# Attention scores as 64-row matmuls of two heads, three products each, without copies of k

### What does this kernel compute?

```python
xn = _group_norm(xf, gn_w, gn_b)
qkv = jnp.einsum('oc,bcl->bol', w_qkv, xn) + b_qkv[None, :, None]
q, k, v = (qkv[:, :ch], qkv[:, ch:2 * ch], qkv[:, 2 * ch:])
weight = jnp.einsum('bct,bcs->bts', q * scale, k * scale)
weight = jax.nn.softmax(weight.astype(jnp.float32), axis=1).astype(weight.dtype)
a = jnp.einsum('bts,bcs->bct', weight, v)
h = jnp.einsum('oc,bcl->bol', w_proj, a) + b_proj[None, :, None]
return (xf + h).reshape(B, C, Hs, Ws)
```

### What does the change do?

The q and k tiles stay in the layout in which their projection leaves them: 128 partitions, head 0 in rows 0 to 63, head 1 in rows 64 to 127, HI and LO side by side in the free dimension. A score tile is made by twelve 64-row matmuls, the heads alternating, three products for each half of the columns. One semaphore now tells that both heads' scores are there; the next unit's scores wait for both exponentials. The copies of k are gone, kk is double-buffered by pair, and an evacuation of a q/k tile is one instruction over 128 partitions on ACT and on DVE where it was two over 64. The filled-in matmuls now come after the scores of both heads.

```diff
--- before.py
+++ after.py
...
         kk = place("kk", 96, [P, 2, 2, L], F32R)
         qq = place("qq", 112, [P, 2, 2, L], F32R)
+        qk_side = {"K": kk, "Q": qq}
         t_split = place("t_split", 96, [P, 2, CH, L], F32R)
         v_sb = place("v_sb", 128, [P, SC, C])
...
         ready = {k: sem(f"{k}_tile_ready") for k in ("QK", "V", "W")}
         evacuated = {k: sem(f"{k}_tile_evacuated") for k in ("QK", "V", "W")}
         qk_tile_hi = sem("qk_tile_hi")
-        scores_ready, max_ready, exp_done = ([sem(f"{n}{h}") for h in range(2)] for n in (
-            "scores_ready", "max_ready", "exp_done"))
+        scores_ready = [sem("scores_ready")]
+        max_ready, exp_done = ([sem(f"{n}{h}") for h in range(2)] for n in ("max_ready", "exp_done"))
         inv_ready, vs_ready, pv_done, a_raw, a_hi, a_done = (sem(n) for n in (
             "inv_ready", "vs_ready", "pv_done", "a_raw", "a_hi", "a_done"))
         a_last = sem("a_last")
...
         @block.sync
         def _(sp):
-            def copy_k(pair, half):
-                sp.wait_ge(evacuated["QK"], tile_count(("K", pair, half))[1])
-                c = cols(half)
-                sp.dma_start(kk[64:128, 0, :, c].bitcast(F32), kk[0:64, 0, :, c].bitcast(F32)).then_inc(k_copied[half], 16)
-                sp.dma_start(kk[0:64, 1, :, c].bitcast(F32), kk[64:128, 1, :, c].bitcast(F32)).then_inc(k_copied[half], 16)
             for i in range(CH):
                 for half in range(2):
                     sp.dma_start(x_in[:, i, cols(half)], x[:, i, cols(half)]).then_inc(x_loaded[i][half], 16)
...
                 if CH - 1 in chunks and 2 in passes:
                     mm.then_inc(ready[tile_count(t)[0]], 1)
-            def scores(k, h):
+            def scores(k):
                 pair, s = k // SC, k % SC
-                if s == 0 and h == 0:
-                    pe.wait_ge(evacuated["QK"], tile_count(("Q", pair, 1))[1])
-                if s % 4 == 0 and h == 0:
-                    pe.wait_ge(k_copied[s // 4], 32 * (pair + 1))
+                if s % 4 == 0:
+                    pe.wait_ge(evacuated["QK"], max(tile_count(("Q", pair, 1))[1], tile_count(("K", pair, s // 4))[1]))
                 if k > 0:
-                    pe.wait_ge(exp_done[h], k)
+                    for h in range(2):
+                        pe.wait_ge(exp_done[h], k)
                 for half in range(2):
-                    for part in (HI, LO):
-                        mm = pe.matmul(s_ps[h][:, cols(half)], kk[:, h, part, s * P:(s + 1) * P], qq[:, pair % 2, h, cols(half)],
-                                       start=(part == HI), stop=(part == LO))
-                mm.then_inc(scores_ready[h], 1)
+                    for n, (a, m) in enumerate(SPLITS):
+                        for h in range(2):
+                            rows = slice(HD * h, HD * (h + 1))
+                            mm = pe.matmul(s_ps[h][:, cols(half)], kk[rows, pair % 2, a, s * P:(s + 1) * P],
+                                           qq[rows, pair % 2, m, cols(half)], start=(n == 0), stop=(n == len(SPLITS) - 1))
+                mm.then_inc(scores_ready[0], 1)
             def values(k):
                 pair, s = k // SC, k % SC
...
             for k in range(UNITS):
                 fill = FILL.get(k, [])
-                scores(k, 0)
+                scores(k)
                 for t, chunks in fill[:1]:
                     fill_tile(t, chunks)
                 if k in EARLY_H:
                     projection(0, [EARLY_H[k]])
-                scores(k, 1)
                 if k > 0:
                     values(k - 1)
                 for t, chunks in fill[1:]:
...
                 n = QK_ORDER.index(t)
                 act.wait_ge(ready["QK"], n + 1)
                 ps = tile_ps[FILL_BANK[t]]
-                if kind == "K":
-                    if pair > 0:
-                        act.wait_ge(scores_ready[1], SC * (pair - 1) + 4 * (half + 1))
-                    dst = [kk[64 * h:64 * h + 64, h, HI, cols(half)] for h in range(2)]
-                    add = [bias0[64 * h:64 * h + 64, BK, pair:pair + 1] for h in range(2)]
-                else:
-                    if pair > 1:
-                        act.wait_ge(scores_ready[1], SC * (pair - 1))
-                    dst = [qq[64 * h:64 * h + 64, pair % 2, h, cols(half)] for h in range(2)]
-                    add = [bq_scaled[64 * h:64 * h + 64, pair:pair + 1] for h in range(2)]
-                for h in range(2):
-                    ins = nc.scalar.activation(dst[h], ps[64 * h:64 * h + 64, :], ACT.Identity, bias=add[h])
-                ins.then_inc(qk_tile_hi, 1)
+                if pair > 1:
+                    act.wait_ge(scores_ready[-1], SC * (pair - 1))
+                add = bias0[:, BK, pair:pair + 1] if kind == "K" else bq_scaled[:, pair:pair + 1]
+                nc.scalar.activation(qk_side[kind][:, pair % 2, HI, cols(half)], ps, ACT.Identity, bias=add).then_inc(qk_tile_hi, 1)
             def attention_hi(pair):
                 act.wait_ge(pv_done, SC * (pair + 1))
...
                 kind, pair, half = t
                 dve.wait_ge(qk_tile_hi, QK_ORDER.index(t) + 1)
                 ps = tile_ps[FILL_BANK[t]]
-                for h in range(2):
-                    rows, other = slice(64 * h, 64 * h + 64), slice(64 - 64 * h, 128 - 64 * h)
-                    if kind == "K":
-                        hi, dst, add = kk[rows, h, HI, cols(half)], kk[rows, h, LO, cols(half)], bias0[rows, BK, pair:pair + 1]
-                    else:
-                        hi, dst = qq[rows, pair % 2, h, cols(half)], qq[other, pair % 2, h, cols(half)]
-                        add = bq_scaled[rows, pair:pair + 1]
-                    ins = nc.vector.scalar_tensor_tensor(out=dst, in0=ps[rows, :], scalar=add, in1=hi.bitcast(F32),
-                                                         op0=ALU.add, op1=ALU.subtract)
-                ins.then_inc(evacuated["QK"], 1)
+                side = qk_side[kind]
+                add = bias0[:, BK, pair:pair + 1] if kind == "K" else bq_scaled[:, pair:pair + 1]
+                nc.vector.scalar_tensor_tensor(out=side[:, pair % 2, LO, cols(half)], in0=ps, scalar=add,
+                                               in1=side[:, pair % 2, HI, cols(half)].bitcast(F32), op0=ALU.add, op1=ALU.subtract)\
+                    .then_inc(evacuated["QK"], 1)
             def v_tile(t):
                 s = t[1]
...
                         qk_tile(t)
             def maximum(k, h):
-                dve.wait_ge(scores_ready[h], k + 1)
+                dve.wait_ge(scores_ready[0], k + 1)
                 nc.vector.tensor_reduce(neg_max[:, k % 2, h:h + 1], s_ps[h][:, :], AX_X, ALU.max, negate=True)\
                     .then_inc(max_ready[h], 1)
```

More of the change, by code:

```diff
@@ L256, in program @@
         wq_loaded, wffn_loaded, wo_loaded = sem("wq_loaded"), sem("wffn_loaded"), sem("wo_loaded")
-        k_copied = [sem(f"k_copied{h}") for h in range(2)]
         const_made, stats_done, gn_chain, gn_tile = sem("const_made"), sem("stats_done"), sem("gn_chain"), sem("gn_tile")
@@ L336, in _ @@
             sp.dma_start(raw_p[:, :, :], w_proj).then_inc(wp_loaded, 16)
-            copy_k(0, 0)
-            copy_k(0, 1)
             sp.wait_ge(ready["V"], SC)
@@ L342, in _ @@
             sp.dma_start(nf4_scale[:, :, :], scales).then_inc(nf4_scale_loaded, 16)
-            copy_k(1, 0)
-            copy_k(1, 1)
             sp.wait_ge(ready["QK"], 8)
             sp.dma_start(wkv_raw[:, :, :], w_kv).then_inc(wkv_loaded, 16)
-            for pair in range(2, PAIRS):
-                for half in range(2):
-                    copy_k(pair, half)
             sp.wait_ge(ready["QK"], 16)
```

### Where does the old version spend its time?

The page is one execution under the profiler, slowest core; times in us unless marked ns, Lnnn a source line. Parts: engine busy times, 40 slices in busy tenths (PEclk is TensorE's granted clock), DMA queues, the critical chain, the costliest instruction groups (busy, mean ns, idle before and its releaser), DMA issues.

```text
span 396.3 us, 4568 instructions; the slowest of 8 cores (389.9 to 396.3 us)
## 1 busy us (share of the span) xinstructions
PE 358.6 (90%) x1612; PEld 245.1 (62%) x1612; DVE 292.5 (74%) x419; ACT 167.8 (42%) x274; POOL 182.1 (46%) x153
## 2 busy tenths in 40 slices
PE   0396999999999989999989999989599999999896
PEld 0374766655555545455534467867487878887676
DVE  3595355488888898888899929788688353679875
ACT  1193333475666536664654744522043332124210
POOL 0164000014776866676676797947240130056440
PEclk9999899999999999999999999999699999999999
DMA  7927000320160202020170010500002000000023
GB/s 159 329 96 200 13 1 2 108 54 0 39 228 2 53 0 54 2 54 0 26 240 1 2 53 1 212 2 1 0 2 106 2 2 0 0 2 0 0 81 132
DMA packets 8086, 22.34 MB, mean 56 GB/s; under 512 B 1280, under 2 KB 1792, under 8 KB 7168
## 3 DMA queue, kind: packets, MB, share of 16 engines
q1 hardware_dynamic: 8064, 22.05, 18.1%
HBM read 15.76 MB, written 2.10 MB: 45 GB/s over the span
## 4 chain that ended last, share of the span: by engine, by line
PE 34%; issue 27%; POOL 24%; DVE 7%; DMA 3%; SPq 1%; ACT 1%; POOLq 0%; DVEq 0%
POOL nf_w L1323 17%; PE fill L384 14%; PE scores L384 11%; DMA raw_qk<-in_w_qk 3%; PE pv_ps L452 2%; POOL total L1355 2%; PE scores L436 2%; DVE vec_split L1050 1%; POOL a_sb L1295 1%; POOL wp L1327 1%; POOL vs L1311 1%; POOL wkv L1300 1%; DVE centred_t L1041 1%; PE pv_ps L570 1%; SPq L322 1%
## 5 line engine op out<-in xcount | busy, mean ns | idle before, releaser
L773 ACT ACTIVATE probs<-scores,neg_max 128x1024 f32<-128x1024 f32 x64 | 71.4, 1116 | 87.3 <-DVE neg_max L916 87.0
L916 DVE TENSOR_REDUCE neg_max<-scores 128x1 f32<-128x1024 f32 x64 | 76.2, 1214 | 17.2 <-PE scores L436 16.6
L436 PE MATMUL scores<-qq,kk 128*128 128x512 f32 x256 | 73.5, 410 | 3.0 <-DMA kk<-kk 2.2
L1323 POOL TENSOR_TENSOR nf_w<-nf_w,nf_pick 128x512 f32<-128x512 f32 x60 | 76.1, 1293 | 0.0
L436 PEld LDWEIGHTS scores<-qq,kk 128*128 128x128 f32 x256 | 45.3, 188 | 36.8 <-ACT probs L773 15.5
L452 PE MATMUL pv_ps<-probs,vs 128*64 128x512 f32 x256 | 62.0, 605 | 5.0 <-POOL vs L1311 4.5
L1311 POOL TENSOR_TENSOR vs<-v_sb,inv_sum 128x128 f32<-128x128 f32 x32 | 12.8, 400 | 95.5 <-DVE inv_sum L1007 95.5
L384 PE MATMUL fill<-xn,wqk 128*128 128x512 f32 x168 | 44.2, 404 | 2.2 <-ACT xn L758 2.2
L929 DVE TENSOR_SCALAR nf_pick<-nf_q 128x512 f32<-128x512 int32 x60 | 39.6, 707 | 0.3
L384 PEld LDWEIGHTS fill<-xn,wqk 128*128 128x128 f32 x168 | 32.6, 195 | 10.9 <-issue 3.3
L452 PEld LDWEIGHTS pv_ps<-probs,vs 128*64 128x64 f32 x256 | 15.5, 136 | 35.5 <-issue 23.9
(11 more groups left out here) (173 smaller groups left out, 565.6 us busy)
## 6 DMA issues: line engine op xcount, KB each, us to landing
kk<-kk SPq DMA_DIRECT2D x16, 256.0 KB, 3.7
x_in<-in_x SPq DMA_DIRECT2D x8, 256.0 KB, 6.8
raw_qk<-in_w_qk SPq DMA_DIRECT2D x4, 512.0 KB, 13.1
wkv_raw<-in_w_kv SPq DMA_DIRECT2D x1, 2048.0 KB, 10.5
x_res<-in_x SPq DMA_DIRECT2D x4, 512.0 KB, 6.5
out<-tok SPq DMA_DIRECT2D x7, 256.0 KB, 2.0
raw_v<-in_w_v SPq DMA_DIRECT2D x1, 1024.0 KB, 12.2
raw_p<-in_w_proj SPq DMA_DIRECT2D x1, 1024.0 KB, 7.8
```

What stands on the lines that cost most here:

```text
L436: mm = pe.matmul(s_ps[h][:, cols(half)], kk[:, h, part, s * P:(s + 1) * P], qq[:, pair % 2, h, cols(half)], start=(part == HI), stop=(part ...
L773: nc.scalar.activation(probs[:, k % 2, h, :], s_ps[h][:, :], ACT.Exp, bias=neg_max[:, k % 2, h:h + 1], accum_out=row_sum[:, k % 2, h:h + 1 ...
L916: nc.vector.tensor_reduce(neg_max[:, k % 2, h:h + 1], s_ps[h][:, :], AX_X, ALU.max, negate=True)\
L1323: nc.gpsimd.tensor_tensor(part, part, nf4_pick[:, add % 4, :], ALU.add).then_inc(nf4_added, 1)
```

### How long did it take before?

| | |
|---|---|
| time, median of 3 runs | 396.25 us (396.05 to 397.04) |
| span of the profiled execution, slowest core | 396.3 us (cores 389.9 to 396.3) |
| PE busy | 358.6 us (90%) |
| DVE busy | 292.5 us (74%) |
| ACT busy | 167.8 us (42%) |
| POOL busy | 182.1 us (46%) |
| score matmuls (L436), first and last start | 39.8 and 225.9 us |
| mean granted TensorE clock of this core | 0.987 |

### What did the forecast say?

Before, PE bounds a unit with DVE close behind; after, scores, maxima and one exponential in sequence. Units about +15 us, first five -2.5, kk copy -2.2: net +10, 406 us, range 392 to 426.

### What happened to the run time?

New time over old: 1.0037, so close to no change.

Over 16 runs each, the changed kernel takes 398.82 us (median; 398.07 to 414.49) beside 397.05 us for the kernel before (394.77 to 399.08). The ratio is 1.0037, with a 95% interval of 1.0019 to 1.0054: slower, by about 1.5 us. One run of the changed kernel, 414.49 us, in which two cores show a granted clock of 0.92 and took 412 and 413 us, is left out of the ratio.

What follows compares the result with a forecast made beforehand.

Steps and rivals of the forecast that it cites:

- nine units (6th to 14th): Attention units ahead of 131 us: 5.3 us before, an estimate; the ring adds 0.7 us each.
- thirteen units: Attention units in 131 to 205 us: 5.7 us each before; the ring adds 0.3 us each.
- last five units: Attention units in 205 to 232 us: about 4.7 us each before; the ring adds 0.9 us each.
- first five units: Four first attention units, filled with 24 matmuls each, and the fifth: each saves 0.5 us, -2.5 us together.
- slowest core up to its first scores: Ahead of the scores, the wait for the first kk copy goes away: -2.2 us.
- The ring: Attention unit: scores 1.7, both maxima 2.33, one exponential with read-out 1.3, handoffs 0.3 us; 5.6 us, nothing running ahead.
- The delay by the tile: Where a q/k tile ends, ACT evacuates it between the exponentials; the second comes 0.8 us later, the unit takes 6.4.
- What the ring costs: Attention units: 5.6 us, every second one 6.4 with a tile; 13 units +0.3, 9 +0.7, 5 +0.9, about +15 us.
- PE's saving where PE binds: Scores in the first five units: twelve matmuls cost 1.7 us where eight cost 2.3; 0.5 us saved per unit.
- the case for a gain, 380 us: Maxima and exponentials fit beside PE work, so 0.6 us a unit over 27 units comes out; faster had chance 0.19.
- The row halves overlap: Score matmuls on rows 0-63 and 64-127 overlap: twelve cost six slots of 0.25 us behind a 0.2 load, 1.7 us.
- The path with 445 us: If the score matmuls' row halves do not overlap, twelve slots make each unit 1.5 us longer; no separate chance given.

### Why was the prediction right or wrong?

The forecast was 406 us, 10 us slower (range 392 to 426). It came out slower, by 1.5 to 1.8 us. The way was right and the size was not.

The main cause of the outcome: the changed kernel makes both heads' scores in one block and starts the next block only when both exponentials are done, so each unit from the sixth on is a ring of scores 1.67 us, two maxima 2.36, the second exponential with its read-out 1.2 and the handoffs 0.2, 5.41 to 5.44 us together, and 5.98 where a q/k tile's evacuation stands between the exponentials. On cores whose clock did not fall, the stretch from the first scores to the last values product grows by it from 189.7 to 195.1 us, +5.4; with maxima over half the columns in both kernels the same stretch is 183.1 and 182.6 us, and the loss is gone. Against that, the slowest core of the profiled runs comes to its first scores 3.8 us earlier and no longer loses 1.6 us to a low clock behind them. The two nearly cancel.

The step of the prediction that failed is the length of the ring, and by it what a unit costs. All the terms, with what the profiled runs show (units counted from values product to values product, core 2 before and core 6 after, the fastest of each):

| term | forecast | measured |
|---|---|---|
| nine units (6th to 14th) | 5.3 to 6.0 us each, +6.3 | 5.35 to 5.67, +2.9 |
| thirteen units | 5.7 to 6.0, +3.9 | 5.64 to 5.56, -1.1 |
| last five units | 4.7 to 5.6, +4.5 | 4.57 to 5.32, +3.7 |
| first five units | -2.5 | -0.2 |
| slowest core up to its first scores | -2.2 | -3.8 |
| falls of the clock behind them | none | -1.6 (before) and +1.0 (after) |
| behind the attention | none | -0.3 |
| sum (of the unrounded terms) | +10 | +0.7 |

Point by point:

- **The ring.** The prediction said that nothing runs ahead any more, as each head has one score buffer, so that a unit takes 5.6 us, and 6.4 with a tile. The ring is there: evacuating the tile behind the second exponential, with no work removed, brought the changed kernel from 398.8 to 395.1 us. Both terms were mis-sized: 5.44 and 5.98 us. The delay by the tile was put at 0.8 us and is 0.57, and the exponential with its read-out and the handoffs at 1.6 us, where they take 1.4.
- **What the ring costs.** The prediction let every second unit have a tile and took 6.0 us as the mean of 22 units and 5.6 of the last five. Only ten of these 27 have one, none of the last seven, and the measured means are 5.67, 5.56 and 5.32 us: some 10 us less in all, as much as the whole forecast loss. The terms of before were close. What a unit pays is the ring's length less what it took before: units bound by PE at 5.3 us pay 0.3 each, light ones at the end pay more, and eight in the middle go from 46.1 to 45.6 us and pay nothing, as they took 5.8 us each already (DVE was busy 40.2 of the 46.1 us and waited for scores once, for 0.8 us).
- **PE's saving where PE binds.** The prediction took 0.5 us off each of the first five units. In the units with 24 fill matmuls the period is 9.37 and 9.39 us before and 9.37 and 9.39 after. In such a unit of before, core 1, the eight score matmuls hold PE for 0.91 and 1.00 us, start to start; after, core 0, the twelve hold it for 1.59. That is 0.32 less. But the fills take longer. The timelines of PE, before and then after, each with the line of the weight loads (PEld) of its first fill behind it:

```profile
58.17 1.07 PE L436 MATMUL scores<-qq,kk 128*128 128x512 f32 x4
59.08 2.88 PE L384 MATMUL fill<-wv,xn 128*128 128x512 f32 x12
61.80 1.07 PE L436 MATMUL scores<-qq,kk 128*128 128x512 f32 x4
...
64.66 3.06 PE L384 MATMUL fill<-wv,xn 128*128 128x512 f32 x12
67.56 1.07 PE L436 MATMUL scores<-qq,kk 128*128 128x512 f32 x4
```

```profile
58.85 2.68 PEld L384 LDWEIGHTS fill<-wv,xn 128*128 128x128 f32 x12
```

```profile
52.60 1.66 PE L423 MATMUL scores<-qq,kk 64*128 64x512 f32 x12
54.19 3.01 PE L370 MATMUL fill<-wv,xn 128*128 128x512 f32 x12
57.13 1.94 PE L439 MATMUL pv_ps<-probs,vs 128*64 128x512 f32 x8
59.00 3.06 PE L370 MATMUL fill<-wv,xn 128*128 128x512 f32 x12
61.98 1.20 PE L423 MATMUL scores<-qq,kk 64*128 64x512 f32 x8
```

```profile
54.19 2.59 PEld L370 LDWEIGHTS fill<-wv,xn 128*128 128x128 f32 x12 [0.36 <-issue]
```

  From its start to the next group's, a fill of twelve takes 2.72 us between two 128-row groups of scores and 2.94 behind 64-row scores; the second fill of the unit, behind the values product, takes 2.90 us ahead of 128-row scores and 2.98 ahead of 64-row ones. So 0.30 of the 0.32 us are given back. The weight loads show where: between groups of one shape the fill's first load starts at 58.85 us, 0.23 ahead of its first matmul (59.08), and behind 64-row scores PEld idles 0.36 us and the load starts with the matmul, at 54.19. Such changes of shape are two in a unit before and four after. The Trainium skill, TensorEngine Tiling (Array Packing), Key Properties, says that a change of the tiling mode drains TensorE. The rows agree with that, but no run here took the change of shape away alone, so that it is the reason is argued and not shown. I had taken the saving of 0.6 us from busy time (73.5 us for 256), which counts each group's tail beside the matmuls that follow it. The same error stood in the case for a gain, 380 us: there was no such sum to be had.
- **The row halves overlap.** Right: 384 records of 411 ns in 54.0 us, and twelve score matmuls take 1.59 to 1.67 us where 1.7 was forecast. The path with 445 us did not come.
- **The front.** The prediction gave -2.2 us, the wait for the first copy of k. Up to the first scores the slowest cores of the profiled runs differ by 3.8 us. 1.6 of them are the start of the first product, which waits for input and lies between 18.4 and 20.9 us on the cores before and between 18.1 and 18.8 after; no part of the change bears on it, and with the maxima over half the columns one core of the changed kernel starts at 20.7 us, so these 1.6 us are luck. 2.2 are the copy's wait and what lies about it. Behind them comes a term that the prediction had at nothing: PE had idled 2.2 us on core 1 of before, and the granted clock then stood at 0.72 in the mean of 40 to 46 us, and at 0.50, the lower of its two levels (1.2 GHz), from 41 to 44. In windows of core 1, before:

```profile
38.00:40.00 2.00, 0.22 (x1) 0.25 (x2) 0.35 (x1) 0.00 (x0) 0.00 (x0) 1.00 1.03 230
40.00:46.00 6.00, 6.00 (x20) 4.77 (x20) 1.23 (x1) 1.21 (x2) 0.00 (x0) 0.72 0.04 10
```

  Twelve fill matmuls took 4.51 us there and 2.90 on core 2, which had not waited. Core 3 waited 2.0 us, its clock fell too (0.76 in 40 to 46 us), and its span is 395.0 us, with a second fall at 205 us; cores 6 and 7 waited 1.6 and 1.1 us, their clock stayed at 1.00, and their spans are 391.7 and 391.6. With the copies issued ahead of the 1 MB load, and nothing else changed, the kernel before takes 393.65 us, 3.6 less. That the wait existed was read; that on two cores it was long and followed by the low clock, and that these two set the time, was not looked at. The spans of the cores said so: 389.9 to 396.3 us before, 394.8 to 397.0 after. Where there was little to win at the front the change costs more than in the time: the median spans of the two dies go from 393.3 and 391.7 to 396.4 and 395.5 us, +3.1 and +3.8, and the fastest core from 389.9 to 394.8.

### What carries over to other kernels?

Before merging two staggered chains into one block, write the ring for each buffer (producer, each consumer in turn, producer again) and compare it with the period of every kind of unit, not with the mean: the ring costs nothing where the unit was already as long (5.8 us here), 0.3 us where PE bound it at 5.3, and most in the light units. An operation put between two links of such a ring, here an evacuation between two exponentials, belongs behind the second. And where the metric is the slowest core, ask first why that core is slower than the others: here the order of two transfers gave 3.6 us in the kernel before, more than anything in the change.

### What did the runs show of the hardware?

- DVE's nf4 step, the same instruction on the same data, took 707 ns in the mean (39.6 us for 60) before and 493 ns (26.8 us) after, with a median of 427 and 418 ns: single ones took up to 1.52 us before. Three of them took 2.71 us beside two operations of POOL (from 177.02 us) and 1.09 us in the changed kernel while POOL idled (184.56 to 185.65 us). The Trainium skill, SBUF — State Buffer, Who interferes with whom, says that DVE in a two-port mode and GpSimd exclude each other from a shared pair of ports; the rows agree in that the longest (1.52 us beside 0.42) is 1.1 us longer, somewhat less than one POOL add (1.29 us). In the new sequence more of these steps fall where POOL is idle, and 12.8 us of DVE time vanish without an edit to them. What that is worth by itself no run shows; with the ring setting the unit, DVE's time was not what it waited for.
- The clock fell in a late unit on six of the eight cores of the changed kernel. On core 0, PE idled 1.9 us ahead of the scores at 208.31 us, the granted clock was 0.60 in the mean of 208 to 211 us and 0.50, the lower level, from 209 to 212, and those twelve score matmuls took 2.70 us instead of 1.66. On core 6 PE idled as long ahead of the same scores, the clock stayed at 1.00, and they took 1.66. Core 0, then core 6:

```profile
202.87 1.66 PE L423 MATMUL scores<-qq,kk 64*128 64x512 f32 x12 [0.85 <-ACT probs L750]
...
208.31 2.70 PE L423 MATMUL scores<-qq,kk 64*128 64x512 f32 x12 [1.91 <-ACT probs L750]
```

```profile
207.71 1.66 PE L423 MATMUL scores<-qq,kk 64*128 64x512 f32 x12 [1.91 <-ACT probs L750]
```

  So the ring's gaps precede the fall, but the same gap did not bring it on every core, and what decides it no run shows. It cost core 0 1.0 us: the two units from there on took 6.5 and 5.75 us, where core 6 has 5.44 and 5.76. In the kernel before one core of eight, core 3, shows a fall in 205 to 232 us (0.65 in 208 to 211 us), behind a stretch in which its PE was busy 1.48 of 3 us.
